# A mixture-of-experts and attention block: rows loaded first and normalised by ScalarE, one-hots of four choices built together

**Profiler page.** The page is one execution under the profiler, slowest core; times in us unless marked ns, Lnnn a source line. Parts: engine busy times, 40 slices in busy tenths (PEclk is TensorE's granted clock), DMA queues, the critical chain, the costliest instruction groups (busy, mean ns, idle before and its releaser), DMA issues.

```text
span 756.5 us, 13088 instructions
## 1 busy us (share of the span) xinstructions
PE 567.6 (75%) x3302; PEld 356.2 (47%) x3346; DVE 544.4 (72%) x1490; ACT 326.4 (43%) x828; POOL 346.8 (46%) x358
## 2 busy tenths in 40 slices
PE   0882423999999999961997994439999999999800
PEld 0781211566665656541455663214666666665500
DVE  3879995777777777746589855976777777777567
ACT  0332440555555555541564572004555555555400
POOL 0410003577777777740001111445777777777500
PEclk9865555999999999995899895559999999999955
DMA  9691004566657677736113011016676676766478
GB/s 328 228 338 42 0 1 116 128 150 156 157 149 157 155 151 158 147 90 250 55 57 112 1 37 47 1 34 134 153 160 150 151 158 154 159 156 148 98 269 292
DMA packets 117876, 102.67 MB, mean 136 GB/s; under 512 B 92790, under 2 KB 101127, under 8 KB 117808
## 3 DMA queue, kind: packets, MB, share of 16 engines
q1 hardware_dynamic: 98288, 56.04, 27.7%
q0 software_dynamic: 15296, 41.60, 22.0%
q10 hardware_dynamic: 4224, 4.19, 1.6%
HBM read 54.00 MB, written 27.08 MB: 107 GB/s over the span
## 4 chain that ended last, share of the span: by engine, by line
PE 47%; DVE 24%; DMA 10%; POOL 10%; issue 5%; ACT 2%; SPq 1%; DVEq 0%; POOLq 0%; ACTq 0%
PE bank L732 19%; PE bank L753 9%; POOL y_dram L371 5%; POOL work L364 4%; PE bank L811 4%; PE bank L720 4%; DVE wexp L975 4%; DVE X L1173 4%; DVE work L1091 3%; PE bank L741 3%; DVE work L1094 3%; DMA work<-work 3%; DMA work<-y_dram 3%; DMA work<-xn_dram,gidx 2%; PE bank L630 2%
## 5 line engine op out<-in xcount | busy, mean ns | idle before, releaser
L732 PE MATMUL bank<-wexp,work 128*128 x948 | 234.6, 384 | 23.8 <-DMA work<-work 20.7
L364 POOL DMA_INDIRECT work<-xn_dram,gidx x158 | 154.2, 976 | 141.2 <-DVE gidx L1121 87.0
L371 POOL DMA_INDIRECT y_dram<-work,sidx x158 | 158.0, 1000 | 63.7 <-issue 38.4
L1142 DVE TENSOR_SCALAR work<-bank,cols 128x256 f32<-128x256 f32 x158 | 85.8, 543 | 115.8 <-ACT work L482 110.0
L482 ACT ACTIVATE work<-bank,cols 128x256 f32<-128x256 f32 x158 | 74.8, 473 | 159.6 <-ACT cols L489 89.4
L732 PEld LDWEIGHTS bank<-wexp,work 128*128 128x128 f16 x948 | 93.0, 98 | 103.3 <-issue 20.8
L753 PE MATMUL bank<-wexp,work 128*128 x948 | 131.3, 274 | 5.2 <-DVE work L1155 5.1
L753 PEld LDWEIGHTS bank<-wexp,work 128*128 128x128 f16 x948 | 81.3, 97 | 30.7 <-issue 8.4
L720 PE MATMUL bank<-biases,pick 128*128 128x256 bf16 (+1 forms) x276 | 88.9, 322 | 0.0
L505 ACT ACTIVATE work<-bank,cols 128x256 f32<-128x256 f32 x158 | 74.9, 474 | 23.9 <-PE bank L753 9.4
L346 POOL TENSOR_TENSOR xs<-xn,xs 128x1024 f16<-128x1024 f32 x8 | 17.1, 2132 | 143.8 <-ACT xs L435 143.8
(11 more groups left out here) (157 smaller groups left out, 624.3 us busy)
## 6 DMA issues: line engine op xcount, KB each, us to landing
work<-y_dram SPq DMA_DIRECT2D x22, 512.0 KB, 4.1
wexp<-in_w_exp SPq DMA_DIRECT2D x14, 768.0 KB, 8.7
yc<-y_dram SPq DMA_DIRECT2D x10, 512.0 KB, 4.4
xn_dram<-xs ACTq DMA_DIRECT2D x8, 512.0 KB, 3.2
work<-xn_dram,gidx POOLq DMA_INDIRECT x158
work<-work SPq DMA_TRANSPOSE x158, 3.4
y_dram<-work,sidx POOLq DMA_INDIRECT x158
X<-in_x SPq DMA_DIRECT2D x4, 512.0 KB, 7.1
```

Of the source, the lines that this page charges most:

```text
L364: nc.gpsimd.indirect_dma_start(out=xg[:, j % UNROLL, :], out_offset=None, in_=xn_dram, in_offset=bass.IndirectOffsetOnAxis(ap=gidx[:, j:j ...
L371: nc.gpsimd.indirect_dma_start(out=y_dram, out_offset=bass.IndirectOffsetOnAxis(ap=sidx[:, j:j + 1], axis=0), in_=yb[:, j % UNROLL, :], in ...
L732: mm = nc.tensor.matmul(acc, xT[u][:, x, c, :], expert(w, e, c * GU, GU), start=False, stop=(c == C - 1 and (x, w) == PARTS[-1]))
L1142: V.tensor_scalar(up[:, b], gu[:, HID:GU], col(T_ULIM), col(T_UNLIM), ALU.min, ALU.max).then_inc(s["up"], 1)
```

**Timings so far.**

| | before |
|---|---|
| time, median of 3 runs | 756.63 us |
| time of the profiled execution | 758.32 us |
| its span | 756.5 us |
| busy share of PE, DVE, ACT, POOL | 75%, 72%, 43%, 46% |
| granted TensorE clock, mean | 0.851 |

**Reference program.**

```python
def ffn(x):                                   # x: 2048 x 256, already layer-normalised
    logits = x @ router_weight.T + router_bias
    top_val, top_idx = top_k(logits, 4)
    scores = softmax(top_val)
    gate_up = x @ gate_up_proj[e] + gate_up_proj_bias[e]        # for each expert e of 16
    gate, up = minimum(gate_up[..., ::2], 7), clip(gate_up[..., 1::2], -7, 7)
    out = ((up + 1) * gate * sigmoid(1.702 * gate)) @ down_proj[e] + down_proj_bias[e]
    return (out * scores).sum(over the 4 chosen experts)

x = x + 0.5 * ffn(layernorm(x))
x = x + attention(layernorm(x))
x = x + 0.5 * ffn(layernorm(x))
```

**Patch.**

- Rows of group 0 are loaded ahead of the constants, the rest ahead of the biases; the biases get a semaphore of their own, and the loads of the weights no longer wait for stores of the normalised rows.
- In the first front ScalarE normalises (x * rstd - mean * rstd) instead of VectorE, table loads of ScalarE stand ahead of their use, TensorE turns group g + 1 ahead of the router of group g, and the bias split moves into the middle of the statistics.
- `scales` takes four operations instead of eight and is parted from `diagonals`; both, and the first two `weights_lo`, move behind the positions.
- The 64 pairs of one-hots become 16 steps, each of two 16-bit operations on two tensors and one on one tensor, for four choices at once; in the second pass GpSimd no longer builds a third of the tile one-hots. The comparison `hot` is in 16 bits. The list of rows is summed straight from PSUM, the expert numbers are packed inside the loop, the softmax weights after the lists.

```diff
+            load_rows(0)
             sp.dma_start(cst[:, :], consts).then_inc(const_in, 16)
             sp.dma_start(cst16[:, :], consts16).then_inc(const_in, 16)
...
-            sp.dma_start(bsrc, bias).then_inc(pw_in, 16)
+            load_rows(2)
+            load_rows(3)
+            sp.dma_start(bsrc, bias).then_inc(bias_in, 16)
             for e in range(EXPERTS):
                 sp.dma_start(raw_places[e], w_exp[:, e, :]).then_inc(w_loaded[e // WB], 16)
-                if e in BEFORE_STORES:
-
-                    g = BEFORE_STORES.index(e)
-                    sp.wait_ge(ffn[0]["xn_stored"][g % 2], 16 * (g // 2 + 1))
...
+            def centred(s, g):
+
+                act.wait_ge(s["centre"], g + 1)
+                if g >= XBUF:
+                    act.wait_ge(s["xlo"], g - XBUF + 1)
+                    act.wait_ge(s["xn_ps"], C * (g - XBUF + 1))
+                for t in range(GT):
+                    m = nc.scalar.activation(xn[:, g % XBUF, t, :], X[:, g * GT + t, :], ACT.Identity,
+                                             bias=shift[:, g % 2, 1, t:t + 1], scale=rstd[:, g % 3, t:t + 1])
+                m.then_inc(s["xn"], 1)
...
+                turns(0)
+                pe.wait_ge(pw_in, 32)
+                for g in range(1, NG):
+                    turns(g)
+                    logits_of(g - 1)
+                for k in range(GRAMS // 2):
+                    gram(0, k)
+                logits_of(NG - 1)
+                for k in range(GRAMS // 2, GRAMS):
+                    gram(0, k)
...
+                if first:
+                    scales(0)
+                    diagonals(1)
+                    weights_lo(0)
+                    scales(1)
+                    weights_lo(1)
+
+                def one_hots(i):
+                    if i >= RING:
+                        dve.wait_ge(s["place_ps"], i - RING + 1)
+                    tiles = tile_hot[:, i % RING]
+                    equal = step(V.tensor_tensor(tiles, iota4[:, 0:TILES, :],
+                                                 jf[:, i, :].unsqueeze(1).to_broadcast([P, TILES, TOP_K]), ALU.is_equal))
+                    V.tensor_tensor(slot_hot[:, i % RING], iota4[:, :, :],
+                                    sf[:, i, :].unsqueeze(1).to_broadcast([P, P, TOP_K]), ALU.is_equal).then_inc(s["slot_hot"], 1)
+                    settled(equal)
+                    tiles = tiles.rearrange("p j k -> p (j k)")
+                    V.tensor_scalar(tiles, tiles, const("tid1")[:, i:i + 1], None, ALU.mult).then_inc(s["tile_hot"], 1)
+
+                for i in range(NT):
+                    if first and i == BATCH2_AT:
+                        diagonals(2)
+                    if first and i == SUMS_AT:
+                        diagonals(3)
+                    one_hots(i)
+                    if first and i + STEP_E < EXPERTS:
+                        weights_lo(i + STEP_E)
...
-                    if first or n % 3 != 2:
-                        V.tensor_scalar(tile_hot[:, n % RING, :], iota16[:, 0:TILES], jf[:, n:n + 1],
-                                        const("tid1")[:, n % NT:n % NT + 1], ALU.is_equal,
-                                        ALU.mult).then_inc(s["tile_hot"], 1)
-                    V.tensor_scalar(slot_hot[:, n % RING, :], iota16, sf[:, n:n + 1], None,
-                                    ALU.is_equal).then_inc(s["slot_hot"], 1)
```

More of the change, by code:

```diff
@@ L61 @@
 GRAMS = WB * WE // P
[L63 to L67, removed]
+BATCH2_AT = 2
+GRAMS_AT = 2
+SUMS_AT = GRAMS_AT + GRAMS // 16
 STEP_E = 2
@@ L128, in macaron_kernel @@
         lowm, iota16, ident16 = cst16[:, 0:P], cst16[:, P:2 * P], cst16[:, 2 * P:3 * P]
+        iota4 = sb("iota4", [P, P, TOP_K], F16)
+        iotae = sb("iotae", [P, EXPERTS, NT], F16)
         wdiag = sb("wdiag", [P, WB, P])
@@ L179, in macaron_kernel @@
         topi = sb("topi", [P, NT, 8], U32)
-        topif = wk_area(256, NT, TOP_K)
-        hot = wk_area(512, TOP_K, EXPERTS, NT)
-        hot2 = wk_area(1536, 2, EXPERTS * NT)
+        topif = wk_area(256, TOP_K * NT // 2).bitcast(F16).rearrange("p (k i) -> p k i", k=TOP_K)
+        hot = wk_area(512, TOP_K * EXPERTS * NT // 2).bitcast(F16).rearrange("p (k e i) -> p k e i", k=TOP_K, e=EXPERTS)
+        hot2 = wk_area(1536, EXPERTS * NT).bitcast(F16).rearrange("p (h n) -> p h n", h=2)
         mask = wk_area(2048, EXPERTS * NT // 2).bitcast(F16)
@@ L188, in macaron_kernel @@
         pos = wk_area(3840, TOP_K * NT)
-        jf = wk_area(3904, TOP_K * NT)
-        sf = wk_area(3968, TOP_K * NT)
+        jf = wk_area(3904, TOP_K * NT // 2).bitcast(F16).rearrange("p (i k) -> p i k", k=TOP_K)
+        sf = wk_area(3968, TOP_K * NT // 2).bitcast(F16).rearrange("p (i k) -> p i k", k=TOP_K)
         posi = wk_area(4032, TOP_K * NT).bitcast(I32)
@@ L198, in macaron_kernel @@
         ecol = wk_area(4240, 1)
-        wsum = wk_area(448, NT)
-        wrec = wk_area(464, NT)
-        codes = wk_area(4244, TOP_K, TILES)
+        wsum = wk_area(4488, NT)
+        wrec = wk_area(4504, NT)
+        codes = wk_area(4244, TOP_K - 1, TILES)
         csum = wk_area(4564, TILES)
@@ L204, in macaron_kernel @@
         ppres = wk_area(4724, TILES)
-        RING = 8
-        slot_hot = wk_area(4804, RING * P // 2).bitcast(F16).rearrange("p (r s) -> p r s", r=RING)
-        tile_hot = wk_area(4804 + RING * P // 2, RING * TILES // 2).bitcast(F16).rearrange("p (r s) -> p r s", r=RING)
+        RING = 3
+        slot_hot = wk_area(4804, RING * TOP_K * P // 2).bitcast(F16).rearrange("p (r s k) -> p r s k", r=RING, k=TOP_K)
+        tile_hot = wk_area(1024, RING * TOP_K * TILES // 2).bitcast(F16).rearrange("p (r j k) -> p r j k", r=RING, k=TOP_K)
         kv = wk_area(2048, GT, 2 * D)
@@ L260, in macaron_kernel @@
         rw = pwt("rw").rearrange("p (c e) -> p c e", c=C)
-        const_in, pw_in, attw_in = map(
-            sem, ("const_in", "pw_in", "attw_in"))
+        const_in, pw_in, bias_in, attw_in = map(
+            sem, ("const_in", "pw_in", "bias_in", "attw_in"))
         w_loaded = [sem(f"w_loaded{b}") for b in range(NG)]
-        table_set, bias_split, bias_stored, bias_rows, ones_set = map(
-            sem, ("table_set", "bias_split", "bias_stored", "bias_rows", "ones_set"))
+        table_set, bias_split, bias_stored, bias_rows, ones_set, iotas_set = map(
+            sem, ("table_set", "bias_split", "bias_stored", "bias_rows", "ones_set", "iotas_set"))
         w_grams, w_diag, w_sums, w_scales, w_hi, w_lo = map(
@@ L277, in signals @@
             return one
-        FFN = ("var std xn xn_ps xnT logit_ps logit wexp_in wexp pre cnt_ps hot slot_hot tile_hot place_ps ecol etile_ps "
+        FFN = ("var std centre xn xn_ps xnT logit_ps logit wexp_in wexp pre cnt_ps hot slot_hot tile_hot place_ps ecol etile_ps "
                "etile gidx sidx xhi xlo tcols gu_ps up prod sig hid ht_ps hid_hi hid_lo y_ps y")
-        ffn = [signals(f"ffn{f}", FFN + (" combined", " combined tile_hot_pool")[f], xn_stored=2, gathered=UNROLL, xturned=UNROLL, scattered=UNROLL,
+        ffn = [signals(f"ffn{f}", FFN + " combined", xn_stored=2, gathered=UNROLL, xturned=UNROLL, scattered=UNROLL,
                        y_back=(YC, YL)[f])
@@ L299, in turn_gathered, with load_rows @@
                                            xg[:, u, :]).then_inc(s["xturned"][u], 16)
+            def load_rows(g):
+                sp.dma_start(X[:, g * GT:(g + 1) * GT, :], x_v[:, g * GT:(g + 1) * GT, :]).then_inc(x_in[g], 16)
+            load_rows(0)
             sp.dma_start(cst[:, :], consts).then_inc(const_in, 16)
             sp.dma_start(cst16[:, :], consts16).then_inc(const_in, 16)
-            for g in range(NG):
-                sp.dma_start(X[:, g * GT:(g + 1) * GT, :], x_v[:, g * GT:(g + 1) * GT, :]).then_inc(x_in[g], 16)
+            load_rows(1)
             sp.dma_start(pw[:, :], pweights).then_inc(pw_in, 16)
             sp.dma_start(rb[:, :], rbias.partition_broadcast(P)).then_inc(pw_in, 16)
-            sp.dma_start(bsrc, bias).then_inc(pw_in, 16)
+            load_rows(2)
+            load_rows(3)
+            sp.dma_start(bsrc, bias).then_inc(bias_in, 16)
             for e in range(EXPERTS):
                 sp.dma_start(raw_places[e], w_exp[:, e, :]).then_inc(w_loaded[e // WB], 16)
-                if e in BEFORE_STORES:
-                    g = BEFORE_STORES.index(e)
-                    sp.wait_ge(ffn[0]["xn_stored"][g % 2], 16 * (g // 2 + 1))
             sp.wait_ge(w_hi, EXPERTS)
@@ L341, in _ @@
             nc.gpsimd.memset(biases[:, :], 0.0).then_inc(ones_set, 1)
+            pool.wait_ge(const_in, 32)
+            nc.gpsimd.tensor_copy(iota4[:, :, :], iota16.unsqueeze(2).to_broadcast([P, P, TOP_K])).then_inc(iotas_set, 1)
+            nc.gpsimd.tensor_copy(iotae[:, :, :],
+                                  const("iota").unsqueeze(2).to_broadcast([P, EXPERTS, NT])).then_inc(iotas_set, 1)
             def split_lo(s, g, xb):
@@ L347, in split_lo @@
```

(202 more changed lines are left out.)

**Outcome.** Faster: a run takes 3.1% less time than it did.

| | before | after |
|---|---|---|
| time, median | 755.94 us (4 runs, 752.22 to 758.21) | 732.36 us (4 runs, 728.26 to 735.37) |
| ratio to before, 95% interval | | 0.9689 (0.9623 to 0.9755) |
| profiled execution, span | 758.32 us, 756.5 us | 730.58 us, 727.8 us |

The kernel is 23.6 us faster by the medians; the two profiled executions differ by 27.7 us. Forecast were 725 us and a range of 711 to 740.

What follows compares the result with a forecast made beforehand. VectorE was taken to set the pace before the first tile loop and in second-pass routing. Gains of 12 + 11 + 7 + 6 less 5 us made 31 us, so 725 us, between 711 and 740 (8 in 10).

Steps and rivals of the forecast that it cites:

- The reading that VectorE sets the pace ahead of the tile loops: Before the first tile loop and in second-pass routing, time taken off VectorE or started earlier comes off the end.
- Rate of the one-hots: Both routing passes: a step of three operations on 320, 512 and 320 elements takes 0.85 us, 13.6 us a pass.
- The forecast gains of 11 and 7 us: New one-hots gain 11 us in the first routing pass and 7 us in the second.
- Earlier start: Start of kernel: with rows loaded first, routing begins near 35 us instead of 47.22, a gain of 12 us.
- TensorE beginning at "about 9 us": Start of kernel: statistics begin near 5 us, and TensorE becomes the pace from about 9 us on.
- the 22 us and half a batch of grams that were counted: Start of kernel: TensorE needs four times 1.96 + 3.61 us, plus some waits and half a batch of grams.
- The new wait for 48 grams: Just before the loop, VectorE waits for a whole batch of 48 grams, costing 5 us.
- Small items: 16-bit comparison about 1 us each pass, shorter tail 1 us each pass, shorter scales some 2 us: 6 us gained.

**Why the prediction was right.**

The main cause of the outcome is the new form of the one-hots. Put alone into the old kernel it made it 17.6 us faster (739.79 us beside 757.38, ratio 0.9746), which is most of the gain of the whole change (23.6 us by its own comparison, 25.0 beside the 757.38). With the one-hots of before put back into the changed kernel it took 746.18 us, 13.8 us more than the changed kernel. In the trace of the one-hots alone the two stretches from the opening of routing to the list of rows shrank by 11.5 and 8.2 us: 64 pairs of operations with one tensor input became 16 steps of 0.78 us. What such an operation costs hardly hangs on its size here: the old one-hot of a tile, 80 elements, showed 294 ns, and an operation with one tensor input on 320 elements in the new form shows 294 ns as well. Fewer operations and the 16-bit rate of the comparisons came in together, and no run parts them. An estimate from the two slopes below: at the f32 rate the 832 elements of a step's two comparisons would take 0.43 us longer, 7 us a pass, so that more than half of the gain hangs on the rate.

The reading that VectorE sets the pace ahead of the tile loops, so that what leaves its chain comes off the end, held: the list of rows of the first pass (list 1) came 18.3 us earlier and that of the second (list 2) 30.6 us earlier in the profile, and the span became 28.7 us shorter. Term by term:

- **Rate of the one-hots, taken as 0.85 us a step between 0.7 and 1.3: right.** The step takes 0.78 us. From 512 to 1024 elements the 16-bit two-tensor operation grows by 267 ns (414 to 681), 0.52 ns an element; the f32 one of the kernel before grows from 691 to 1224 ns, 1.04 ns an element. The Trainium skill (VectorE: DVE Perf Modes, on what auto-detection checks) states the double rate for two-source operations whose tensors are all 16-bit with unit step; by that, these rows agree. The forecast gains of 11 and 7 us measured 11.5 and 8.2 in the run with the one-hots alone.
- **Earlier start, taken as 12 us: mis-sized.** It measured 8.7 us in the profile, and 6.2 to 7.8 in the three other profiles that have the new start (in the two lowest of them a cast ahead of the opening took 1.3 and 1.5 us longer beside a subtraction of GpSimd). The step that failed is TensorE beginning at "about 9 us". VectorE began its statistics at 5.36 us as forecast, but the statistics of group 1 stand ahead of the scale and shift of group 0 and waited for their rows until 8.28; ScalarE normalised from 10.47 to 12.54, and TensorE's first transposes began at 12.69. From there its four groups took to 36.7 us, close to the 22 us and half a batch of grams that were counted. This profile was a lucky one: the last router products took 1.79 us in it and 3.35 in the three others.
- **The new wait for 48 grams, taken as 5 us: right.** VectorE waited 5.4 us. Batches 0 and 1 of the grams share a PSUM bank, so batch 1 can start only when `scales(0)` has read it, and that now stands behind the working out of the positions. With a bank of its own for batch 1 and its grams run right behind batch 0, the wait vanished from the trace; the kernel took 727.80 us, 4.6 less, but the ranges of the two sets of runs overlap.
- **Small items (comparison, end of routing, scales), taken as 6 us: not kept in full.** The end behind the loop fell from 2.9 to 1.2 us in the second pass, of which 1.0 went into the loop as packing, and the scales of a batch fell from 1.5 to 0.65 us. The 16-bit comparison fell from 1.92 to 0.61 us in the first pass and from 1.89 to 0.61 in the second. But the addition behind it in the first pass took 2.39 us, for it fell on a 2.12 us subtraction of GpSimd; with that subtraction cut to one column it took 0.43. This collision was not foreseen.

So of 8.7 us won by the start only 2.4 were left at the first one-hot (60.96 against 63.33 us before), for the wait for grams took 5.4 and the collision 2.0, and the shorter comparison gave 1.3 back. In the two profiles, though, the terms nearly add up: up to list 1 they promised 22 us (12 + 11 + 4 of the small items - 5) and 18.3 came, in the second routing 9 and 10.5 came, 28.8 of 31 together. That 30.6 us at list 2 come so near to 31 is partly luck, for 1.8 of them lie in the tile loop and attention, which were not changed. The medians differ by 23.6 us only. The remaining 5 us are no term of the sum but lie mostly between executions: the profiled one of before was slower than its median by 2.4 us, that of after faster than its median by 1.8.

**What to carry to other kernels.**

When a loop issues many small operations, count what a pair costs in the chain of waits and ask whether several can be one operation on 16-bit tensors; here four pairs, 1.5 us together, became one step of 0.78. When work is moved along an engine's order, look up what shares its PSUM bank and what another engine runs at the new place: 5.4 us of a start that was 8.7 us earlier went to the one and 2 us to the other. Of a chain that starts earlier, take the first operation that waits for data, not the first that can run.

**What the runs showed of the hardware.**

Three VectorE operations with two SBUF inputs did not run beside GpSimd's two-input subtraction, whether on 4, 320 or 512 elements: a scale-and-shift of four elements took 1.73 us in place of 0.17, as this line of the chain of the changed kernel shows, and GpSimd's subtraction of 17.85 to 19.97 us ended just as it did.

```profile
18.27 1.73 DVE shift L958
```

It goes both ways: the subtraction that took 2.12 us elsewhere took 3.62 us when it was issued just behind a 1.73 us weight half of VectorE (54.78 to 56.50 us in the kernel with early grams), and then held the next one-hot until its own end. The Trainium skill (SBUF — State Buffer, on who interferes with whom) says that a VectorE instruction with two SBUF inputs contends with a GpSimd instruction that reads SBUF; these runs agree, with waits of 1.5 to 2 us.

Operations with one tensor input seem to be held as well, by their timing; no run moved the subtraction away from these two. The cast of 64 elements that took 1.69 us in place of 0.22 ended at 40.92 us, the subtraction beside it at 40.85. In the kernel before, the normalising on VectorE took 3.78 us for a group that ran beside a subtraction (30.05 to 32.21 us), and 1.38 us for the one that did not:

```profile
18.18 1.38 DVE L899 TENSOR_SCALAR xn<-X,mv,rstd 128x256 f32<-128x256 f32 x4
...
29.23 3.78 DVE L899 TENSOR_SCALAR xn<-X,mv,rstd 128x256 f32<-128x256 f32 x4
```

If so, giving the normalising to ScalarE also took it out of GpSimd's way; how much of the earlier start that makes was not run alone.
